# A graph network's attention: last softmax round, last sums and output stages rearranged

**Trace summary.** One profiled execution on the slowest core, in us unless ns is written; L12 is line 12 of the kernel. 1 busy time (PEld: TensorE's weight loads), 2 busy tenths in 40 slices (PEclk: granted clock), 3 DMA queues, 4 the chain that ended last, 5 costly groups with the idle time before them and its releaser, 6 DMA issues.

```text
span 6435.0 us, 111294 instructions
## 1 busy us (share of the span) xinstructions
PE 3903.9 (61%) x20158; PEld 2762.0 (43%) x20158; DVE 3130.3 (49%) x8280; ACT 1109.3 (17%) x2896; POOL 4643.8 (72%) x4696
## 2 busy tenths in 40 slices
PE   1555555555555555555455555689999984555556
PEld 0433344434334433343333333556666663334345
DVE  7433333433333433333533333489999997222334
ACT  1100000000000000000100000278788773000001
POOL 7777777777777677777677777577777753777775
PEclk7665666665665766666566666899999996565667
DMA  2222222222222222222222222277766751222222
GB/s 60 79 54 55 54 55 54 73 54 55 54 55 54 67 54 55 54 55 55 63 55 54 54 54 55 58 154 155 154 154 153 154 124 34 55 55 55 55 55 56
DMA packets 409749, 467.51 MB, mean 73 GB/s; under 512 B 116193, under 2 KB 317123, under 8 KB 409075
## 3 DMA queue, kind: packets, MB, share of 16 engines
q0 software_dynamic: 149008, 306.61, 19.2%
q1 hardware_dynamic: 215124, 132.51, 9.2%
q10 hardware_dynamic: 44958, 21.26, 1.3%
HBM read 434.53 MB, written 27.81 MB: 72 GB/s over the span
## 4 chain that ended last, share of the span: by engine, by line
POOL 49%; issue 18%; PE 17%; DVE 8%; DMA 3%; ACTq 3%; ACT 1%; SPq 0%; DVEq 0%; POOLq 0%
POOL pool L870 48%; DMA pool<-table,src_col 3%; PE psum L1125 3%; PE psum L1047 2%; PE psum L1101 2%; PE psum L1083 2%; PE psum L1090 2%; ACTq L510 2%; PE psum L1012 1%; ACTq L574 1%; PE psum L1076 1%; PE psum L1068 1%; PE psum L1053 1%; DVE work L1944 1%; PE psum L999 1%
## 5 line engine op out<-in xcount | busy, mean ns | idle before, releaser
L870 POOL DMA_INDIRECT pool<-table,src_col x3800 | 3641.7, 958 | 1239.6 <-issue 1126.4
L1047 PE MATMUL psum<-pool 128*128 x8300 | 1842.9, 392 | 2156.5 <-SPq L627 1531.5
L1047 PEld LDWEIGHTS psum<-pool 128*128 128x128 f32 x8300 | 1607.0, 283 | 2648.3 <-issue 2639.8
L1828 DVE TENSOR_TENSOR work<-work,psum 128x1024 f32 x520 | 635.0, 1221 | 3043.2 <-PE psum L1053 3043.2
L1838 DVE TENSOR_SCALAR pool<-iota_f,rel_col,ew_col 128x128 f32<-128x128 f32 x3320 | 894.4, 358 | 9.2 <-ACT work L1190 5.3
L842 POOL DMA_INDIRECT gath<-table,src_col x520 | 513.6, 988 | 176.0 <-issue 143.2
L1053 PE MATMUL psum<-zero_rows,iota_b 128*128 128x512 bf16 x1040 | 516.1, 597 | 0.0
L1037 PE MATMUL psum<-zero_rows,iota_b 128*128 128x512 bf16 x1040 | 487.4, 567 | 11.8 <-DVE work L1828 9.0
L1308 ACT ACTIVATE pool<-psum 128x512 f32<-128x512 f32 (+1 forms) x104 | 55.7, 561 | 1947.7 <-PE psum L999 1945.0
L842 POOL DMA_INDIRECT ew_col<-table,src_col x312 | 304.3, 975 | 95.2 <-issue 94.3
L1308 ACT ACTIVATE pool<-psum,gcn_bias 128x512 f32<-128x512 f32 (+1 forms) x26 | 17.1, 659 | 1898.0 <-PE psum L999 1898.0
(11 more groups left out here) (247 smaller groups left out, 3924.1 us busy)
## 6 DMA issues: line engine op xcount, KB each, us to landing
pool<-table SPq DMA_DIRECT2D x7040, 0.5 KB
pool<-table ACTq DMA_DIRECT2D x7040, 0.5 KB
pool<-table,src_col POOLq DMA_INDIRECT x3800
pool<-edge_attr SPq DMA_DIRECT2D x832, 64.0 KB
pool<-step_masks SPq DMA_DIRECT2D x624, 48.0 KB
pool<-rel_rows SPq DMA_DIRECT2D x208, 128.0 KB
table<-work ACTq DMA_DIRECT2D x48, 256.0 KB
gath<-table,src_col POOLq DMA_INDIRECT x520
```

What stands on the lines that cost most here:

```text
L870: gp.indirect_dma_start(out=gath_ring[:, i % RING, :], out_offset=None, in_=source[:, :], in_offset=bass.IndirectOffsetOnAxis(ap=src_col[: ...
L1047: pe.matmul(window_sums(w)[:, bass.ds(places[s % REGS], 1), :].rearrange("p a d -> p (a d)"), hot_ring[:, s % HOT_RING, :], all_slots[:, b ...
L1828: v.tensor_tensor(into, into, window_sums(a), ALU.add).then_inc(steps.added, 1)
```

**Old kernel.**

| | us |
|---|---|
| median of 3 runs | 6437.31 (6431.28 to 6438.21) |
| profiled execution | 6436.84 |
| its span | 6435.0 |
| GpSimd busy | 4643.8 (72%) |
| TensorE busy | 3903.9 (61%) |
| VectorE busy | 3130.3 (49%) |
| ScalarE busy | 1109.3 (17%) |
| last attention sum ends (timeline) | 5318.6 |
| join on VectorE | 5319.5 to 5364.6 |
| output stages, to the first gather of the last pass | 5364.6 to 5427.7 |
| last pass | 5427.7 to 6435.0 |

**Reference program.**

```python
score = (_segment_softmax(in_m * SCALE, dst, N) + _segment_softmax(out_m * SCALE, dst, N)
         + _segment_softmax(diag_m * SCALE, dst, N)) * att
h = jax.ops.segment_sum(score[..., None] * v[dst], dst, num_segments=N)   # v = node_h @ Wv.T + bv
h = h.reshape(N, NUM_HEADS * HEAD_DIM)
out = h @ Wo.T + bo
return jax.nn.leaky_relu(out, negative_slope=0.1)
...
x = x + _L2_gnn_ref(...)
h = jnp.maximum(_layernorm(x, axis=-1), 0.0)
x = x + _L3_gnn_ref(h, edge_index, ...)
```

**Modification.** In the end of attention, the last round's softmax is made with the two groups that follow it instead of four, and the last eight ends use two banks each for the transposed values and for the sums, with the next transpose ahead of each sum. In the output stages, both biases are written into the bank by a matmul of a row of ones with the bias row, ahead of the products; the weighting by the score moves from GpSimd to VectorE, where it takes the place of the bias add; ScalarE writes 0.1 times the product to the stage tile, and VectorE takes the maximum of it and the product.

```diff
         B_ATTR, B_QS, B_QD, B_K, B_END, B_SUM = range(6)
         B_LOGIT = (6, 7)
         ON_VECTOR = 2
+        TAIL_ENDS = NG - 2 * QUADS
+
+        def end_bank(c):
+
+            return psum[:, B_ATTR if c >= TAIL_ENDS and c % 2 else B_END, :]
+
+        def sum_bank(c):
+
+            return psum[:, B_QS if c >= TAIL_ENDS and c % 2 else B_SUM, :]
+
+        def same_bank(c):
+
+            return c - 1 if c <= TAIL_ENDS else c - 2
+
 
 
         NC = NB * SOFT
...
                         in_offset=bass.IndirectOffsetOnAxis(ap=src_col[:, s:s + 1], axis=0)
                         ).then_inc(qsrc_here[n // GROUP % len(qsrc_here)], 16)
 
-            for k in range(NGR + OUT_LAG):
-                if k < NGR:
-                    lo, hi = groups[k]
-                    by_head = QV[:, lo:hi, :].rearrange("p b (h d) -> p (b h) d", h=HEADS)
-                    gp.wait_ge(m_dropped, SCORE_MADE)
-                    gp.wait_ge(v_dense.drained, v_dense.before + k + 1)
-                    gp.tensor_tensor(by_head, by_head, spread(score_rows[:, lo * HEADS:hi * HEADS].rearrange(
-                        "p (n a) -> p n a", a=1), 2, HEAD_DIM), ALU.mult).then_inc(v_weighted, 1)
-                if k >= OUT_LAG:
-                    g = k - OUT_LAG
-                    lo, hi = groups[g]
-                    gp.wait_ge(o_dense.drained, o_dense.before + g + 1)
-                    gp.tensor_tensor(X[:, lo:hi, :], X[:, lo:hi, :], stage[:, g % 4, 0:(hi - lo) * P].rearrange(
-                        "p (b d) -> p b d", b=hi - lo), ALU.add).then_inc(x_added, 1)
+            for g, (lo, hi) in enumerate(groups):
+                gp.wait_ge(o_dense.drained, o_dense.before + g + 1)
+                gp.tensor_tensor(X[:, lo:hi, :], X[:, lo:hi, :], stage[:, g % 4, 0:(hi - lo) * P].rearrange(
+                    "p (b d) -> p b d", b=hi - lo), ALU.add).then_inc(x_added, 1)
             gathers(gp, 5, table[1], passes[4])
 
         def gathers(gp, which, source, steps):
...
                                     lambda g: pe.wait_ge(norm_att.normed, norm_att.before + g + 1)), GIN_LAG)
             attention_tensor(pe)
             pe.wait_ge(ends_added, QUADS * NG)
-            dense_pair(dense_stages(pe, v_dense, [v_rows], ["Wv"], lambda g: pe.wait_ge(norm_v_normed, g + 1)),
-                       dense_stages(pe, o_dense, [QV], ["Wo"], lambda g: pe.wait_ge(v_weighted, g + 1)), OUT_LAG)
+            dense_pair(dense_stages(pe, v_dense, [v_rows], ["Wv"], lambda g: pe.wait_ge(norm_v_normed, g + 1), "bv"),
+                       dense_stages(pe, o_dense, [QV], ["Wo"],
+                                    lambda g: pe.wait_ge(v_dense.drained, v_dense.before + g + 1), "bo"), OUT_LAG)
             pe.wait_ge(o_dense.drained, o_dense.before + NGR)
             products(pe, passes[4], dense_stages(pe, sage_dense, [AGG, Y], ["Wl", "Wr"], scaled(2)))
 
...
             for stage_of in dense_stages(pe, d, sources, names, given):
                 stage_of()
 
+        def bias_row(name, n):
+            return spread(bias[0:1, BI[name], :].rearrange("p (a d) -> p a d", a=1), 1, n)
+
         def dense_pair(first, second, lag):
 
             for k in range(NGR + 1 + lag):
...
 
             return k if K > 1 else 2 * d.side + g % 2
 
-        def dense_stages(pe, d, sources, names, given):
+        def dense_stages(pe, d, sources, names, given, bias_name=None):
 
 
             K = len(sources)
...
                     pe.wait_ge(d.drained, d.before + g - 1)
                 elif g == 0 and d.before:
                     pe.wait_ge(d.drained, d.before)
+                if bias_name:
+                    pe.matmul(psum[:, 4 + 2 * d.side + g % 2, 0:(hi - lo) * P].rearrange("p (b d) -> p b d", d=D),
+                              ones_line[:, :], bias_row(bias_name, hi - lo), start=True, stop=False)
                 for i in range(hi - lo):
                     for k, w in enumerate(names):
                         ins = pe.matmul(psum[:, 4 + 2 * d.side + g % 2, i * P:(i + 1) * P],
                                         tr[:, 2 * (k + d.side) + g % 2, i * P:(i + 1) * P],
-                                        weights[:, WI[w], :], start=(k == 0), stop=(k == K - 1))
+                                        weights[:, WI[w], :], start=(k == 0 and not bias_name),
+                                        stop=(k == K - 1 and (not bias_name or i == hi - lo - 1)))
                 ins.then_inc(d.multiplied, 1)
 
             def stage_at(k):
...
                 if j == 0:
                     pe.wait_ge(num_made, r + 1)
                 if c >= 1:
-                    pe.wait_ge(ends_copied, c)
+                    pe.wait_ge(ends_copied, same_bank(c) + 1)
                 for k, run in enumerate((m_run[0:ROWS, cur, 1:BANK + 1], den_run[0:ROWS, cur, :], num_run[0:ROWS, cur, :])):
-                    ins = pe.transpose(psum[:, B_END, k * ROWS:(k + 1) * ROWS], run[:, j * P:(j + 1) * P], ident[0:ROWS, 0:ROWS])
+                    ins = pe.transpose(end_bank(c)[:, k * ROWS:(k + 1) * ROWS], run[:, j * P:(j + 1) * P], ident[0:ROWS, 0:ROWS])
                 ins.then_inc(runs_turned, 1)
 
             def ends_sum(c):
...
                 pe.wait_ge(ends_hot_vector, ON_VECTOR * (c + 1))
                 pe.wait_ge(ends_hot_scalar, c + 1)
                 if c >= 1:
-                    pe.wait_ge(ends_added, QUADS * c)
+                    pe.wait_ge(ends_added, QUADS * (same_bank(c) + 1))
                 for q in range(QUADS):
-                    ins = pe.matmul(psum[:, B_SUM, q * ACCW:(q + 1) * ACCW].rearrange("p (k i h) -> p k i h", k=3, i=KINDS),
+                    ins = pe.matmul(sum_bank(c)[:, q * ACCW:(q + 1) * ACCW].rearrange("p (k i h) -> p k i h", k=3, i=KINDS),
                                     hot[:, two * QUADS + q, :], values[:, :, :, q, :], start=True, stop=True)
                 ins.then_inc(ends_summed, 1)
 
...
             keys(0)
             for g in range(NG + 2 * QUADS + 1):
                 c = g - 2 * QUADS
-                if 0 <= c < NG:
+                if 0 <= c <= TAIL_ENDS:
                     ends_turn(c)
                 if g + 1 < NG:
                     turn_group(g + 1)
                 if g < NG:
                     logits(g)
+                if TAIL_ENDS <= c < NG - 1:
+                    ends_turn(c + 1)
                 if 0 <= c < NG:
                     ends_sum(c)
 
...
                     ins = act.activation(v_rows[:, b, :], X[:, b, :], ACT.Relu, bias=ln_shift[:, b:b + 1], scale=ln_rstd[:, b:b + 1])
                 ins.then_inc(norm_v_normed, 1)
 
+            def slope_rows(g):
+                lo, hi = groups[g]
+                act.wait_ge(o_dense.multiplied, o_dense.before + g + 1)
+                if g >= 4:
+                    act.wait_ge(x_added, g - 3)
+                act.activation(stage[:, g % 4, 0:(hi - lo) * P], psum[:, 6 + g % 2, 0:(hi - lo) * P], ACT.Copy,
+                               scale=SLOPE).then_inc(o_sloped, 1)
+
             act.wait_ge(ends_summed, NG)
             for g in range(NGR // 2):
                 again(g)
...
             for k in range(NGR + OUT_LAG + 3):
                 if k < NGR:
                     dense_copy(act, v_dense, 1, ACT.Copy, k)
+                if 0 <= k - OUT_LAG - 1 < NGR:
+                    slope_rows(k - OUT_LAG - 1)
                 if 0 <= k - OUT_LAG < NGR:
                     dense_copy(act, o_dense, 1, ACT.Copy, k - OUT_LAG)
                 if 0 <= k - OUT_LAG - 2 < NGR:
...
                 act.wait_ge(runs_turned, c + 1)
                 if c >= 2:
                     act.wait_ge(ends_summed, c - 1)
-                act.activation(ends[:, c % 2, :], psum[:, B_END, 0:3 * ROWS], ACT.Copy).then_inc(ends_copied, 1)
+                act.activation(ends[:, c % 2, :], end_bank(c)[:, 0:3 * ROWS], ACT.Copy).then_inc(ends_copied, 1)
 
             def ends_one_hot(c):
                 r, j = divmod(c, GROUP)
...
                 if g + 2 < NG:
                     block_rows(g + 2)
                 part_round, part = divmod(g, QUADS)
-                if 1 <= part_round <= ROUNDS and part in (1, 2):
+                if 1 <= part_round < ROUNDS and part in (1, 2):
                     softmax_exp(part_round - 1, part)
+                if g == NG:
+                    softmax_exp(ROUNDS - 1, 1)
+                    softmax_exp(ROUNDS - 1, 2)
 
 
         def vector(v):
...
             v.tensor_copy(iota_b[:, :], iota_f[:, :]).then_inc(constants_made, 1)
             v.memset(zero_rows[:, :], 0.0).then_inc(constants_made, 1)
             v.memset(ones_row[:, :], 1.0)
+            v.memset(ones_line[:, :], 1.0)
             v.wait_ge(constants_made, MADE_IDENT)
             v.tensor_copy(first_hot.rearrange("p (a b) -> p a b", b=WINDOW), spread(ident[:, 0:P:WINDOW].rearrange(
                 "p (a b) -> p a b", b=1), 2, WINDOW)).then_inc(constants_made, 1)
...
                 if k < NGR:
                     lo, hi = groups[k]
```

(23 more changed lines are left out.)

**After the run.** About level: a run takes 0.22% more time than it did.

The changed kernel takes 6448.73 us (median of 27 runs, 6444.07 to 6464.14), the kernel before 6437.18 us in the same runs (27 runs, 6431.0 to 6439.72). The ratio is 1.0022, with a 95% interval of 1.0016 to 1.0028: slower, by 11.5 us. The profiled execution took 6449.95 us.

The account below looks back on a forecast made before the run. The stretch before the final pass, bound by GpSimd's gathers and waiting for the stored table, was taken to lie wholly on the chain setting the end. Terms -4 + 4 + 12 gave about +12 to +14 us: 6451 us, range 6437 to 6466.

Parts of the forecast that it names:

- the attention's end: Last attention groups: two banks let copy run beside previous sum, leaving TensorE about 2.4 us; last sum ends about 4 us earlier.
- the start of the output stages: Ahead of the first output group: three bias matmuls stand at half clock, +4 us.
- their pace: Twelve output groups: about 5.1 us a group, some 58 us against 46.6, +12 us.
- the early softmax: End of attention: softmax blocks VectorE's adds earlier instead, so not all of the 3.14 us stop comes back; no separate size.
- the ring: Output stages: ScalarE's slope, VectorE's maximum and statistics, root, normalising and copy follow in program order, about 5.1 us a group.
- TensorE at 4.4 us: Output stages: two bias matmuls lift TensorE from 2.7 to about 4.4 us a group at full clock.
- the price of the bias matmul: Output stages: each bias matmul over 512 columns costs about what the whole product does, 1.06 us.
- The rival that it named: Output stages: ScalarE's chain overlaps better, TensorE stays at full clock, about 4 us a group, 6427 us; over 0.2% faster: 0.06.
- if the clock fell to half in gaps: Output stages: TensorE's clock could fall to half in the gaps and add 5 to 10 us more.

**Why the prediction was right.**

It gave 6451 us (6437 to 6466) and slower; 6448.73 us was measured, 11.5 us over the kernel before, ratio 1.0022 (1.0016 to 1.0028). Whether this is more than 0.2% stays inside that interval, and the chances of 0.52 and 0.42 on either side of that bound were as close. Its sum was -4 us for the attention's end, +4 for the start of the output stages and +12 for their pace; measured in the profiled executions were -6.25, +6.57 and +13.23. The signs and the paths were right. That the total came out so near is in part luck, since the first two errors cancel.

**The main cause.** In the output stages the change relieves VectorE, which set the pace of 4.03 us a group, and puts two new limits of 5.1 us in its place: TensorE's bias matmuls, and a ring in program order through ScalarE and VectorE (root, normalising, copy, slope, maximum, statistics, next root). The twelve steps from the first to the thirteenth output group grew by 13.23 us, from 46.58 to 59.81. Either limit alone holds the pace of 5.1 us. Without the bias matmuls the pace was 5.11 us and TensorE waited up to 2.5 us for ScalarE; with the slope back on VectorE it was 5.15 us and VectorE waited 1.46 us for TensorE; with neither it was 3.6 to 4.2 us. In times: taking the bias matmuls away saved 9.1 us, taking the slope off ScalarE 3.1 us (within the noise), and both together 19.6 us (from +11.5 to -8.05, the value bias left out). The two savings alone add up to 12.2 us only, which fits two limits side by side. They are no measure of the pace alone, for the bias matmuls also stand ahead of the first output group, and without them the clock rose 4.4 us after the first value group was taken and not 12 us.

**The attention's end: right way, too small.** The prediction gave it 4 us, from 2.4 us of TensorE's own work for each of the last sums and an unpriced delay by the early softmax. The stretch from the sum of column 199 to the join's large add became 6.25 us shorter, and with this part alone the kernel took 6429.49 us, 5.7 us under before. The mis-sized step that can be named is the pace: the starts are 2.15 us apart, where the kernel before had 2.96. The busy times of a transpose and a sum, 0.69 and 1.87 us, add up to 2.56, but the transposes start 1.67 us after the sum, before its shown time is over; start to start is what adds up. At 0.25 us for each of some seven sums this makes 1.75 of the 2.25 us that were missing. The prediction did not split off what the softmax would cost, so the rest cannot be assigned.

**The start of the output stages: right way, too small.** The prediction gave 4 us for three bias matmuls at half clock ahead of the first output group. The phase from the first value group to the first output group grew by 6.57 us, from 8.04 to 14.61. From start to start the three bias matmuls took 1.97, 2.00 and, with the clock rising in it, 1.33 us: 5.30 in place of 4. A term was missing beside them: VectorE can take the group only after ScalarE's slope, 1.90 us after the product's start (5371.78 to 5373.68) where it was 1.10 (5371.58 to 5372.68), so 0.80 us. The other 0.47 us lie in the products and transposes beside the bias matmuls. The clock rose at about 5371 in both the old and the new trace, though TensorE's work set in at 5365.48 in the old and 5359.91 in the new, and with the slope on VectorE only 20 us after it set in, in an execution that was 6.5 us over its median. So the 5.30 us hold for the profiled execution; in another the clock may rise elsewhere. That also fits the spread: 20 us over 27 runs of the changed kernel, 9 us over 27 of the one before; but the clock was seen only in the profiled executions, so for the spread this is argued and not shown.

**The pace: the right number, with one of its two reasons missed.** The prediction summed the ring (slope 0.6, maximum 0.6, statistics 1.5, root and gap 0.5, normalising 1.6, copy 0.5) to about 5.1 us, and 12 groups to +12 us. Neither sum is exact: the six terms make 5.3, and twelve times 5.1 is 61, not the 58 from which 46.6 was taken. Measured were 5.11 us with the ring alone, and in the changed kernel seven steps of 5.15 us and five that took 23.75 together, 59.81 in all. The rounding down stood in for the shorter last steps, which was not argued.

But the prediction put TensorE at 4.4 us, below the ring, and TensorE was at 5.15. The step that failed is the price of the bias matmul. The prediction said that one costs what a product does, 1.06 us, and yet lifted TensorE by 0.85 us for each; by its own figure two would have made 4.8 us. What counts is the half group of transposes, bias and product at full clock: 1.33 us from product to product in the old trace, 2.58 us in the new (5397.54 to 5400.12). That is 1.25 us for each bias, because the matmul itself takes 1.05 us to the product's start, and the transposes and the product beside it grew from 0.43 and 0.90 us to 0.53 and 1.00. The trace shows one reason: the first weights of transposes behind a product are loaded 0.11 us ahead of their matmul (5398.43 and 5398.54), but those of the bias matmul, and those of the product behind it, begin with their matmul (5396.49 and 5397.54), so nothing hides them. In the Trainium skill, the page "TensorE: Matmul & The Clock Gate", section "Part 2: What happens when you issue a matmul", says that weights are pulled ahead so that the next tile's load runs under the present matmul. The trace agrees for the transposes and not for the two loads around the bias matmul. The same section of the Trainium skill says that the load's time goes by its columns and not by its rows. The trace agrees: two loads of one row took 0.29 us, two of 128 rows in attention 0.30. The matmul of one row, 1.12 us, was no cheaper than the 1.02 us of a 512-column matmul of 128 rows in attention.

**What it meant for the forecast.** The error in TensorE's price did not show in the total, since the ring was as long. Had the prediction left out the ring and trusted 4.4 us for TensorE, it would have given some 12 x 4.4 = 53 us for the twelve groups, 7 us under what was measured. The rival that it named, that the ring overlaps and TensorE keeps 4 us, had 6427 us, 10 us under the kernel before. The kernel without bias matmuls and without the slope on ScalarE came to 8 us under it: about that rival's time, but for a kernel that does not have the change's two costs.

The prediction also allowed 5 to 10 us more if the clock fell to half in gaps. It did not: TensorE was busy for 39.9 of the 40 us from 5375 to 5415, and the granted clock was 1.00. It was the kernel before that had this: TensorE stood idle for 2.53 us up to 5384.65, the granted clock was 0.66 from 5385 to 5390, and VectorE then waited 1.75 us for the product, so that one step between value groups took 5.44 us and not 4.03.

**What to carry to other kernels.**

Moving work off the engine that sets the pace gains only as far as the next limit lies below, and the next limit can be a chain that runs through two engines' program order with neither engine full (here 54% and 67% busy): sum it start to start, around the whole loop. A row of ones times a bias row is not a small matmul: here it took 1.05 us from its start to the next instruction's, as long as the product that it served. Where two limits tie, undo each by itself and both together, for the profile puts the waits down to whichever came last.

**What the runs showed of the hardware that I had not expected.**

- A matmul of a single row (1x512, f32, two instructions) took 1.12 us at full clock and 2.07 us at half clock; one of 128 rows took 1.02 us at full clock.
- The first weight load of the bias matmul and that of the product behind it started no earlier than their matmuls, where a transpose's came 0.11 us ahead; the transposes and the product beside it took 0.10 us longer each.
- The clock rose 3.6 us (no bias matmuls: half clock at 5357.53, full at 5361.08), 6 us (before: 5365.48 and 5371.58), 11 us (changed) and 20 us (slope on VectorE) after TensorE's work set in. In the Trainium skill, the page "TensorE: Matmul & The Clock Gate", section "Part 1: The HAM clock gate", says that the number of matmuls run at the lower clock varies from run to run of one kernel. Here the kernels differ as well, so the runs show that the moment moves, and not which part of that is chance.
